# Routed results in planes by lower and higher expert, loaded behind waits on register values

**Profiler page.** The page is one execution under the profiler, slowest core; times in us unless marked ns, Lnnn a source line. Parts: engine busy times, 40 slices in busy tenths (PEclk is TensorE's granted clock), DMA queues, the critical chain, the costliest instruction groups (busy, mean ns, idle before and its releaser), DMA issues.

```text
span 718.9 us, 14748 instructions
## 1 busy us (share of the span) xinstructions
PE 639.7 (89%) x4352; PEld 391.8 (54%) x4352; DVE 548.9 (76%) x1881; ACT 447.8 (62%) x998; POOL 317.6 (44%) x444
## 2 busy tenths in 40 slices
PE   3769799999999999999999999999767989999960
PEld 2646454444444546444545444444266978887850
DVE  3657899999999896999697999883555866565645
ACT  4751076888888676778576777778613536565630
POOL 4941422323223361233686133665553616665650
PEclk9965579999999998999899999999977999999995
DMA  4685012122114102112222121311282123232319
GB/s 139 184 256 149 16 37 54 28 56 53 23 44 114 45 19 51 51 46 75 78 65 66 41 56 48 96 32 51 62 260 70 61 49 91 83 95 82 89 58 336
DMA packets 82942, 59.53 MB, mean 83 GB/s; under 512 B 40256, under 2 KB 69696, under 8 KB 82864
## 3 DMA queue, kind: packets, MB, share of 16 engines
q1 hardware_dynamic: 77072, 47.17, 24.4%
q0 software_dynamic: 4320, 8.92, 3.7%
q10 hardware_dynamic: 1472, 2.51, 0.9%
HBM read 32.45 MB, written 23.48 MB: 78 GB/s over the span
## 4 chain that ended last, share of the span: by engine, by line
PE 61%; DVE 11%; DMA 4%; issue 4%; SPq 4%; POOL 3%; ACT 1%; ACTq 0%; POOLq 0%; DVEq 0%
PE ps_out L1255 15%; PE ps_scores L1201 13%; PE ps_max L245 11%; PE ps_ffn L1697 4%; DVE masked L264 3%; DVE row_max L267 2%; PE ps_ffn L1680 2%; PE ps_ffn L1682 2%; PE ps_ffn L1681 2%; PE ps_ffn L1660 2%; PE ps_ffn L1689 2%; POOL x_sorted L366 2%; DMA spare<-y_tok 1%; PE ps_max L495 1%; SPq L226 1%
## 5 line engine op out<-in xcount | busy, mean ns | idle before, releaser
L1070 ACT ACTIVATE probs<-ps_scores 128x512 f32<-128x512 f32 (+2 forms) x640 | 306.5, 563 | 110.4 <-PE ps_scores L1201 109.3
L245 PE MATMUL ps_max<-k_rows,q_diag 64*128 64x512 f32 (+7 forms) x768 | 226.8, 404 | 15.5 <-DMA q_diag<-q_parts 6.7
L264 DVE CUSTOM_DVE_ANT_0 masked<-ps_max,mask_bf 128x384 bf16<-128x384 f32 (+7 forms) x512 | 204.9, 452 | 20.3 <-PE ps_max L245 19.5
L1201 PE MATMUL ps_scores<-q_diag,k_rows 64*128 64x512 f32 (+2 forms) x640 | 210.0, 424 | 0.1
L267 DVE TENSOR_REDUCE row_max<-ps_max 128x1 f32<-128x512 f32 x256 | 166.2, 684 | 13.4 <-PE ps_max L245 12.4
L1201 PEld LDWEIGHTS ps_scores<-q_diag,k_rows 64*128 64x128 f32 x640 | 103.6, 191 | 117.0 <-ACT probs L1070 104.6
L1255 PE MATMUL ps_out<-probs,v_one 128*32 128x512 f32 (+3 forms) x1536 | 161.5, 508 | 2.0 <-POOL probs L967 1.9
L245 PEld LDWEIGHTS ps_max<-k_rows,q_diag 64*128 64x128 f32 x768 | 120.2, 198 | 68.1 <-DVE row_corner L264 31.3
L967 POOL TENSOR_SCALAR_AFFINE_SELECT probs<-probs 128x512 f32<-128x512 f32 x128 | 81.7, 639 | 162.6 <-ACT probs L1070 162.3
L1432 POOL DMA_INDIRECT y_tok<-y,rows x71 | 68.0, 958 | 55.8 <-DVE y L1515 55.2
L366 POOL DMA_INDIRECT x_sorted<-token_rows,position x64 | 63.7, 995 | 31.3 <-issue 14.4
(11 more groups left out here) (206 smaller groups left out, 837.7 us busy)
## 6 DMA issues: line engine op xcount, KB each, us to landing
rows<-x_sorted SPq DMA_DIRECT2D x71, 65.0 KB, 1.9
q_diag<-q_parts SPq DMA_DIRECT2D x64, 72.0 KB
k_rows<-k_parts SPq DMA_DIRECT2D x60, 64.0 KB
heads_out<-heads SPq DMA_DIRECT2D x128, 18.0 KB
x_all<-in_L_attn_x SPq DMA_DIRECT2D x4, 512.0 KB
q_parts<-qh SPq DMA_DIRECT2D x8, 256.0 KB, 3.1
k_parts<-kh SPq DMA_DIRECT2D x8, 256.0 KB, 3.2
q_parts<-ql SPq DMA_DIRECT2D x8, 256.0 KB, 3.5
```

The lines of the kernel that those rows point to most:

```text
L245: ins = nc.tensor.matmul(mx.ps[:, bank, at:at + n], keep["q_diag"][slot][rows, i, :, :].rearrange("p h r -> p (h r)"), keep["k_rows"][slot ...
L264: ins = nc.vector.tensor_tensor_reduce(mx.masked[use % 2][:, at:at + n], src, keep["mask_bf"][:, HALF - n:HALF], 1.0, 2.0 * MASKED, ALU.ad ...
L1070: nc.scalar.activation(probs[:, c % SLOTS_P, h:h + together, 0:w], ps_scores[:, i % 4, 0:together * w].rearrange("p (h w) -> p h w", h=tog ...
L1201: nc.tensor.matmul(out, k_rows[slot][rows, P * j:P * j + P], moving, start=True, stop=True).then_inc(scores_done, 1)
```

**Old kernel.**

- time, median of 3 (lowest to highest): 718.25 us (716.54 to 718.64)
- the profiled execution: its time, its span: 720.86 us, 718.9 us
- TensorE busy: 639.7 us, 89%
- VectorE busy: 548.9 us, 76%
- ScalarE busy: 447.8 us, 62%
- GpSimd busy: 317.6 us, 44%
- GpSimd, one TENSOR_TENSOR of 128x512 f32 (line 380, x6): 1281 ns
- chain that ended last: PE 61%, DVE 11%, DMA 4%, issue 4%, SPq 4%, POOL 3%

**Computes.**

```python
gates = sigmoid(xf @ Wg)
vals, idx = top_k(gates, 2);  vals = vals / vals.sum(-1)
w[token, idx] += vals
shared = silu(xf @ Ws1) * (xf @ Ws3) @ Ws2
h = silu(einsum('td,edf->tef', xf, We1)) * einsum('td,edf->tef', xf, We3)
routed = einsum('tef,efd,te->td', h, We2, w)
x = x + (shared + routed) / 3
```

**Change tried.** A token's result for its expert of lower number now goes to the first plane, the one for its higher expert to the second (the `plane` operations: on VectorE for the last two batches, on GpSimd in `weigh` for the first two). VectorE works out, in six steps at slots 8 to 13, how many slots must be stored at four points: when experts 0 to 6 are through, and when the rows of expert 7 are through for batches 0 and 1, batch 2 and batch 3. SyncE reads these counts into registers at slots 24, 32, 40 and 48, waits on them, and loads the first plane at the first point and the second plane in three parts at the others. ScalarE stores the output. GpSimd adds the first plane's chunks 5, 6 and 7 after its last scatter; VectorE adds the other five, and then the second plane. In the last batch, the final step of `choose` comes before the copy of the counts.

```diff
+POINTS = B
+DUE_READ_AT = (24, 32, 40, 48)
+POOL_ADDS = (5, 6, 7)
...
         then(dve, rt, nc.vector.tensor_tensor(rt.token_row[:, tiles, 1, D], rt.second[:], rt.total[:], ALU.mult))
+        then(dve, rt, nc.vector.tensor_tensor(rt.plane[:], rt.picked[:, 0, :], rt.picked[:, 1, :], ALU.is_lt))
+        then(dve, rt, nc.vector.tensor_scalar(rt.plane[:], rt.plane[:], float(B * S), None, ALU.mult))
+        then(dve, rt, nc.vector.tensor_tensor(result_row(rt, b, 0), rt.token_id[:, 0, tiles], rt.plane[:], ALU.add))
+        then(dve, rt, nc.vector.tensor_tensor(result_row(rt, b, 1), rt.token_id[:, 1, tiles], rt.plane[:], ALU.subtract))
+def result_row(rt, b, k):
+    return rt.token_row[:, TB * b:TB * b + TB, k, D + 1].bitcast(I32)
...
+    pool_then(pool, rt, nc.gpsimd.tensor_tensor(rt.plane[:], rt.picked[:, 1, :], rt.picked[:, 0, :], ALU.subtract))
+    pool_then(pool, rt, nc.gpsimd.tensor_scalar(rt.plane[:], rt.plane[:], 0.0, float(B * S), ALU.is_gt, ALU.mult))
+    pool_then(pool, rt, nc.gpsimd.tensor_tensor(rt.result_f[:, 0, :], rt.token_id[:, 0, tiles], rt.plane[:], ALU.add))
+    pool_then(pool, rt, nc.gpsimd.tensor_tensor(rt.result_f[:, 1, :], rt.token_id[:, 1, tiles], rt.plane[:], ALU.subtract))
+    for k in range(TOP):
+        pool_then(pool, rt, nc.gpsimd.tensor_copy(result_row(rt, b, k), rt.result_f[:, k, :]))
...
-        def load_results(eng, k):
+        def load_results(eng, k, chunks):
             src = rt.y_tok[B * S * k:B * S * k + B * S, :].rearrange("(p t) d -> p t d", t=T)
-            for i in range(Y_RING):
-                eng.wait_ge(y_stored[i], 16 * len(range(i, SLOTS, Y_RING)))
-            for c in range(CHUNKS):
+            for c in chunks:
                 eng.dma_start(routed[:, c, k, :, :], src[:, SC * c:SC * c + SC, :]).then_inc(routed_in[k][c], 16)
...
                 load_rows(j, first[j % LOADS])
-            load_results(sp, 0)
-            for c in range(CHUNKS):
-                sp.wait_ge(final_done, c + 1)
-                sp.dma_start(out_tiles[:, SC * c:SC * c + SC, :], x_all[:, SC * c:SC * c + SC, :]).then_inc(stored, 16)
-            sp.wait_ge(stored, 16 * CHUNKS)
+                if j in DUE_READ_AT:
+                    point = DUE_READ_AT.index(j)
+                    sp.wait_ge(due_done, 1)
+                    counts[point] = nc.values_load_multi_w_load_instructions(
+                        due[0:1, Y_RING * point:Y_RING * point + Y_RING], engines=(mybir.EngineType.SP,), min_val=16, max_val=16 * RING_SLOTS // Y_RING)[1]
+            def wait_for_slots(point):
+                for i in range(Y_RING):
+                    sp.wait_ge(y_stored[i], counts[point][i])
+            wait_for_slots(0)
+            load_results(sp, 0, range(CHUNKS))
+            for point, chunks in ((1, range(4)), (2, (4, 5)), (3, (6, 7))):
+                wait_for_slots(point)
+                load_results(sp, 1, chunks)
+            for i in range(Y_RING):
+                sp.wait_ge(y_stored[i], 16 * len(range(i, SLOTS, Y_RING)))
...
+            pool.wait_ge(y_read, SHARED)
+            for c in POOL_ADDS:
+                tiles = slice(SC * c, SC * c + SC)
+                pool.wait_ge(routed_in[0][c], 16)
+                nc.gpsimd.tensor_tensor(x_all[:, tiles, :], x_all[:, tiles, :], routed[:, c, 0, :, :], ALU.add).then_inc(pool_added, 1)
...
+            def find_points(step):
+                if step == 0:
+                    then(dve, rt, nc.vector.tensor_tensor(last_before[:], rt.earlier[:, 0:B, 0:B], in_last[:].rearrange("p (a b) -> p a b", a=1).to_broadcast([P, B, B]), ALU.mult))
+                    then(dve, rt, nc.vector.reduce_sum(so_far[:], last_before[:], AX))
...
+                if step == 5:
+                    nc.vector.tensor_scalar(due[:], due_f[:].rearrange("p c i -> p (c i)"), 16.0, None, ALU.mult).then_inc(due_done, 1)
...
+            choose(nc, dve, rt, B - 1, CHOOSE_STEPS - 1)
             copy_counts(nc, dve, rt, B - 1, ps_counts)
-            choose(nc, dve, rt, B - 1, CHOOSE_STEPS - 1)
...
-            for c in range(CHUNKS):
+                if 8 <= j < 14:
+                    find_points(j - 8)
+            by_vector = [c for c in range(CHUNKS) if c not in POOL_ADDS]
+            for c in by_vector:
                 tiles = slice(SC * c, SC * c + SC)
                 dve.wait_ge(routed_in[0][c], 16)
                 nc.vector.tensor_tensor(x_all[:, tiles, :], x_all[:, tiles, :], routed[:, c, 0, :, :], ALU.add).then_inc(first_added, 1)
-                dve.wait_ge(first_added, c + 1)
+            for c in range(CHUNKS):
+                tiles = slice(SC * c, SC * c + SC)
+                if c in POOL_ADDS:
+                    dve.wait_ge(pool_added, POOL_ADDS.index(c) + 1)
+                else:
+                    dve.wait_ge(first_added, by_vector.index(c) + 1)
                 dve.wait_ge(routed_in[1][c], 16)
                 nc.vector.tensor_tensor(x_all[:, tiles, :], x_all[:, tiles, :], routed[:, c, 1, :, :], ALU.add).then_inc(final_done, 1)
...
-            load_results(act, 1)
+            for c in range(CHUNKS):
+                act.wait_ge(final_done, c + 1)
+                act.dma_start(out_tiles[:, SC * c:SC * c + SC, :], x_all[:, SC * c:SC * c + SC, :]).then_inc(stored, 16)
+            act.wait_ge(stored, 16 * CHUNKS)
```

More of the change, by code:

```diff
@@ L41 @@
 ROW_RING, Y_RING = 12, 6
+RING_SLOTS = -(-SLOTS // Y_RING) * Y_RING
 LOADS, GROUP = 8, 24
 PAD_STEPS = 2
-CONSTS = 15
+CONSTS = 16
+POINTS = B
+DUE_READ_AT = (24, 32, 40, 48)
+POOL_ADDS = (5, 6, 7)
 MASKED = -1.0e30
@@ L304, in __init__ @@
         self.shared_down = sb("shared_down", [P, 2, D])
-        self.best, self.second, self.total, self.pick = (sb(n, [P, TB]) for n in ("best", "second", "total", "pick"))
+        self.best, self.second, self.total, self.plane = (sb(n, [P, TB]) for n in ("best", "second", "total", "plane"))
+        self.picked, self.result_f = sb("picked", [P, TOP, TB]), sb("result_f", [P, TOP, TB])
+        self.token_id, self.ring_slots = sb("token_id", [P, TOP, T]), sb("ring_slots", [P, RING_SLOTS])
         self.equal, self.rest = (sb(n, [P, TB, NE]) for n in ("equal", "rest"))
@@ L404, in pick @@
         then(dve, rt, nc.vector.tensor_tensor(rt.equal[:], rt.equal[:], over_tiles(rt.descending[:]), ALU.mult))
-        then(dve, rt, nc.vector.reduce_max(rt.pick[:], rt.equal[:], AX))
-        then(dve, rt, nc.vector.tensor_tensor(rt.chosen[:, k, :, :], over_tiles(rt.descending[:]), over_experts(rt.pick[:]), ALU.is_equal))
+        then(dve, rt, nc.vector.reduce_max(rt.picked[:, k, :], rt.equal[:], AX))
+        then(dve, rt, nc.vector.tensor_tensor(rt.chosen[:, k, :, :], over_tiles(rt.descending[:]), over_experts(rt.picked[:, k, :]), ALU.is_equal))
     if step == 0:
@@ L993, in constants @@
                                         pattern=[[1, NE * TB]], channel_multiplier=-1).then_inc(rt.const_step, 1)
-                nc.gpsimd.iota(rt.token_row[:, :, :, D + 1:ROW].bitcast(I32), pattern=[[1, T], [B * S, TOP]], base=0, channel_multiplier=T).then_inc(rt.const_step, 1)
-                for m, pattern, base in ((rt.region_start, [[REGION, NE]], -1), (rt.tile_counts, [[P, T]], 0), (rt.slot_numbers, [[1, SLOTS]], 0)):
+                nc.gpsimd.iota(rt.token_id[:], pattern=[[B * S, TOP], [1, T]], base=0, channel_multiplier=T, allow_small_or_imprecise_dtypes=True).then_inc(rt.const_step, 1)
+                for m, pattern, base in ((rt.region_start, [[REGION, NE]], -1), (rt.tile_counts, [[P, T]], 0), (rt.slot_numbers, [[1, SLOTS]], 0), (rt.ring_slots, [[1, RING_SLOTS]], 0)):
                     nc.gpsimd.iota(m[:], pattern=pattern, base=base, channel_multiplier=0, allow_small_or_imprecise_dtypes=True).then_inc(rt.const_step, 1)
@@ L1345, in feed_forward @@
         pad_at_f = sb("pad_at_f", [P, NE])
+        in_last, so_far, last_before = sb("in_last", [P, B]), sb("so_far", [P, B]), sb("last_before", [P, B, B])
+        last_over, last_tiles, points = sb("last_over", [P, B, T]), sb("last_tiles", [P, B]), sb("points", [P, POINTS])
+        passed, due_f, due = sb("passed", [P, POINTS, RING_SLOTS]), sb("due_f", [P, POINTS, Y_RING]), sb("due", [P, POINTS * Y_RING], I32)
         pad_at, slot_offset, slot_expert = sb("pad_at", [P, NE], I32), sb("slot_offset", [P, SLOTS], I32), sb("slot_expert", [P, SLOTS], I32)
@@ L1357, in feed_forward @@
         ps_logits, ps_counts = ps_small[:, 0:TB * NE], ps_small[0:NE * TB, P:2 * P]
-        ps_rank, ps_total = ps_small[:, 2 * P:2 * P + NE * TB], ps_small[:, 3 * P:3 * P + NE]
+        ps_rank, ps_total = ps_small[:, 2 * P:2 * P + NE * TB], ps_small[:, 3 * P:3 * P + B * NE]
         pad_ready, spare_out, padded = sem("pad_ready"), sem("spare_out"), sem("padded")
@@ L1366, in feed_forward @@
         y_out, y_stored, routed_in = sem("y_out"), sems("y_stored", Y_RING), [sems(f"routed_in{k}_", CHUNKS) for k in range(TOP)]
-        first_added, final_done, stored = sem("first_added"), sem("final_done"), sem("stored_f")
```

(31 more changed lines are left out.)

**Predicted.** Transfers and then VectorE's adds were taken to bound the kernel's tail. The span was to end 10.4 us earlier, less about 1 us of costs: 9.4 us less, 708.9 us, range 706.0 to 712.5.

**Effect.** Faster: a run takes 0.84% less time than it did.

| | before | after |
|---|---|---|
| time, median of 10 runs beside each other | 718.07 us (714.58 to 723.34) | 712.26 us (709.43 to 716.73) |
| ratio, with its 95% interval | | 0.9916 (0.9888 to 0.9945) |
| the profiled execution: time, span | 720.86, 718.9 us | 711.16, 709.2 us |
| tail: start of VectorE's last copy of a slot to the end of the span | 24.0 us | 17.0 us |
| slots: first to last split of a slot's rows on ScalarE | 105.5 us | 106.0 us |

The change makes the kernel 6.0 us faster (4.0 to 8.0), by the ratio, 0.8% of its time. The profiled executions lie 9.7 us apart, and that is too much: about 3 us of it had come about before the slots began (584.7 against 581.4 us for the first split), and among the profiled executions of this study that start lies anywhere from 576.9 to 584.7 us.

The account below looks back on a forecast made before the run.

Parts of the forecast that it names:

- 10.4 us less from the tail: Tail: with loads beside the slots, the span ends near 708.5 us, 10.4 us earlier.
- The main cause of the gain: Tail: lower plane's loads (2.1 MB) start some 12 us before the end; before, 9.83 us of loads followed the last store.
- before VectorE wants them: Tail: GpSimd's three adds, about 1.28 us each, start near 697.1 us and end by 701 us, ahead of VectorE's need.
- the two ways that the prediction gives: Behind the last add: 5.2 us as in the old kernel, or 5.6 to 7.8 us of stores from about 700 us.
- in three steps while the last slots run: End of the slots: the upper plane's loads follow the lower plane's in three parts, leaving only arithmetic behind the slots.
- The costs: Routing's four operations fit into VectorE's 2.47 us idle; six small operations between slots, attention and traffic may cost about 1 us.
- The path to a slower kernel: Slots: SyncE's four register reads and waits delay row loads, slots run dry over 3 us each, 721 us; slower: chance 0.04.

**Why the prediction was right in its direction and too large in its size.**

The prediction was 708.9 us, 9.4 us less than before: 10.4 us less from the tail and 1 us of costs. Measured were 712.26 us, 6.0 us less (4.0 to 8.0), close to the upper end of the stated range of 706.0 to 712.5. The tail runs from VectorE's last copy of a slot's result to the end of the span; the slots are the 71 blocks of 128 sorted rows that are computed ahead of it. In the traces the tail fell by 7.0 us, from 24.0 to 17.0, and the slots grew by 0.5 us.

- The main cause of the gain was named rightly: loads of results that stood behind the slots now run beside them, so the tail is shorter. With both planes loaded late again, and VectorE's adds in the old order, the kernel took 1.0015 times the old time (0.9986 to 1.0043) and its tail was 23.6 us, so nothing of the gain is left without the early loads; with late loads and the new order of the adds the tail was 27.4 us. With all adds on VectorE, the lower plane (results of a token's expert of lower number) early and the upper one late gave a tail of 19.7 us, and both early 15.3 us.
- The step that failed: the prediction let GpSimd's three adds run beside VectorE's, at 1.28 us each, ending by 701 us "before VectorE wants them", and VectorE go on at 0.66 us an add. GpSimd's adds came when forecast and took 1.26 us each. But VectorE's fourth add stood still while they ran, 4.60 us instead of 0.68, and so 3.9 us were lost. VectorE's last add ended 12.0 us into the tail; the forecast amounts to 9.0 us (703.9 - 694.94). The difference is only 3.0 us because VectorE's other adds followed each other after 0.60 us and not 0.66, which gave back some 0.8 us; that was luck. These 3.0 us are most of the miss of the tail, 17.0 us against a forecast 13.6.
- The other 0.4 us are a sum that does not come out. Thirteen adds of 0.66 us from 695.2 us end at 703.8 us, and neither of the two ways that the prediction gives from there leads to its end at 708.5 us: 703.9 + 5.2 is 709.1, and 5.6 to 7.8 us from 700 us end at 705.6 to 707.8. The forecast thus leaves 4.6 us behind VectorE's last add; measured were 5.0 us (704.2 to 709.2).
- That GpSimd was the cause is shown by two runs. With no adds on GpSimd, VectorE made all sixteen adds in 9.7 us without a gap, though transfers of 295 to 307 GB/s wrote into the same buffer, and the tail was 15.3 us. With six adds on GpSimd, one add of VectorE's took 7.10 us, and the tail was 19.6 us. So the part of the change that was to relieve VectorE cost 1.8 us of the tail; the times alone do not show it, 0.9905 of the old time without GpSimd's adds (0.9871 to 0.9939) and 0.9916 with them (0.9888 to 0.9945). The Trainium skill, "SBUF — State Buffer", section "SBUF: two separate sides", states that VectorE and GpSimd share a pair of ports under an exclusive lock: of a VectorE operation with two SBUF inputs and a GpSimd operation that reads SBUF, the one that starts first has the pair for its whole instruction, and the other blocks. Both adds here are of that kind, and the 4.60 and 7.10 us agree with such a block. The starts in the trace do not tell who gets the pair: the record of VectorE's fourth add begins at 694.17 us, 0.34 us ahead of GpSimd's first add, and yet VectorE stood still. The same section of the Trainium skill says that engines and transfers do not contend within SBUF; the sixteen adds beside 295 to 307 GB/s agree with that.
- The upper plane "in three steps while the last slots run" came later than thought. Its first load was issued at 691.39 us, 0.8 us before VectorE's last copy. SyncE waited for slots' stores. Their landing had taken 2.2 us in the median and 4.2 at most in the kernel before; beside the lower plane's loads it took up to 6.2 us. VectorE did not wait for the upper plane here, as GpSimd held it until 698.2 us; with only two of the lower plane's adds on VectorE and six on GpSimd it waited 1.65 us for it.
- The costs were of the right order: the four operations in the routing went into VectorE's idle time, which fell from 2.47 to 1.20 us, and the slots grew by 0.5 us, of which about 0.3 us lie beside VectorE's six new steps. The path to a slower kernel, slots that run dry behind SyncE's register reads, did not come about: TensorE's waits for the split rows were the same before and after, 3.9 us in all.

What stays open: tail and slots together make 6.4 us of gain, and the time fell by 6.0 us. In the five further kernels too the time lies above what tail and slots make of it, by 0.8 to 1.8 us. Each of these differences is within its interval, tail and slots come from one trace of each kernel, and four of the five share the same runs of the kernel before. But the sign is always the same, so the change may cost about 1 us ahead of the slots, where it adds operations to the attention; that was not tried.

**What to carry to other kernels.**

Ask of each transfer at the end of a kernel which part of the earlier work it needs; sorting the results so that half of them are final before the last stage let 2.1 MB of loads run beside the slots here. Before work is given to GpSimd to relieve VectorE, look whether the operations of both read two SBUF operands: here VectorE's add stood still while GpSimd's ran, so that three adds of 1.26 us on GpSimd cost more than the three of 0.60 us that VectorE was spared. A step of a change that seems harmless should be tried without it; here the tail was 1.8 us shorter without the adds on GpSimd.

**What the runs showed of the hardware that was not expected.**

- VectorE did not get its turn between GpSimd's adds. Three adds in a row held it from 694.51 to 698.21 us, six from 697.69 to 704.24 us, and its add ended about 0.55 us after GpSimd's last one both times. GpSimd's adds took 1.26 us each all the while, no longer than in the kernel before (1.28 us).
- In the trace such a stall is not idle time. It appears as one very long instruction, 4597 and 7101 ns beside medians of 682 and 679, and with three adds on GpSimd the chain of waits ascribed it to a load that had nothing to do with it. The longest duration of a group tells more here than its busy time.
- Scattered stores land later beside bulk loads: the landing of a slot's scatter took 2.2 us in the median and 4.2 at most in the kernel before. After the change it took up to 6.2 us while the lower plane came in at 321 to 339 GB/s, and 6.6 us for the last one, beside the upper plane. So loads that wait for such stores start later, too.
